# Issuing the staging stores of a transformer layer from ScalarE's DMA queue in place of GpSimd's

### What does this kernel compute?

```python
x = x + 0.5 * ffn(layernorm(x), w_gate_up, w_down)
x = x + attn(layernorm(x), time_decay, time_first, mix_k, mix_v, mix_r, Wk, Wv, Wr, Wo)
x = x + 0.5 * ffn(layernorm(x), w_gate_up, w_down)

def ffn(x, w_gate_up, w_down):        # activations rounded to 8 bits, weights to -1, 0, 1
    a, b = split(bitlinear(x, w_gate_up))          # 2048 -> 2 x 8192
    return bitlinear(silu(a) * b, w_down)          # 8192 -> 2048

def attn(...):                        # shifted = x one step earlier
    k = (x*mk + shifted*(1-mk)) @ Wk.T             # v, r likewise; r = sigmoid(...)
    rwkv = scan over time of (k, v)                # num = e^-w num + e^k v, den likewise
    return (r * rwkv) @ Wo.T
```

### What does the change do?

Four groups of stores move from GpSimd's queue to ScalarE's: the output of the down projection (`x1d`, later `out_cT`; 32 stores), v (`vsp`, 16), the k results (`kvsp`, 64) and the output of the attention (`x2d`, 16), each of 1 MB. ScalarE now waits for the VectorE instruction that fills the buffer, and for the last store on the same semaphore, before it issues. The `zd` and `bounce` stores stay with GpSimd.

```diff
--- before.py
+++ after.py
@@ -744,8 +744,9 @@
                             in0=tmp[:, 0:512], scalar=0.5, in1=RS4(l),
                             op0=ALU.mult, op1=ALU.add))
                         res4_dv[l] = p.cnt["DV"]
-                    p.wait("gpsimd", "DV", p.cnt["DV"])
-                    p.dma("gpsimd", tsem, lambda e, hq=hq, ti=ti, eb=eb:
+                    p.wait("scalar", "DV", p.cnt["DV"])
+                    p.wait("scalar", tsem, p.cnt[tsem])
+                    p.dma("scalar", tsem, lambda e, hq=hq, ti=ti, eb=eb:
                           e.dma_start(out=dst4(hq, ti), in_=rows2[:, eb:eb + 2048]))
 
                 p.wait("vector", "PE", p.cnt["PE"])
@@ -1023,8 +1024,9 @@
                             out=stg[:, t * 512:(t + 1) * 512], in_=pb[b][:]))
                         set_bank_free(b)
                         if t == 3:
-                            p.wait("gpsimd", "DV", p.cnt["DV"])
-                            p.dma("gpsimd", tsem, lambda e, dc=dc, stg=stg:
+                            p.wait("scalar", "DV", p.cnt["DV"])
+                            p.wait("scalar", tsem, p.cnt[tsem])
+                            p.dma("scalar", tsem, lambda e, dc=dc, stg=stg:
                                   e.dma_start(out=vsp[dc], in_=stg[:, 0:2048]))
                     elif evac == "k":
                         rsl = t % 2
@@ -1060,10 +1062,9 @@
                         ev_sg[("kv_dv", rsl)] = p.cnt["DV"]
                         ev_sg[("kdv", (dc * 4 + t) % 2)] = p.cnt["DV"]
                         ksem = f"TS{t + 4 * (dc % 2)}"
-                        p.wait("gpsimd", "AC", acab)
-                        p.wait("gpsimd", "DV", p.cnt["DV"])
-                        p.wait("gpsimd", ksem, p.cnt[ksem])
-                        p.dma("gpsimd", ksem, lambda e, dc=dc, t=t, stg=stg:
+                        p.wait("scalar", "DV", p.cnt["DV"])
+                        p.wait("scalar", ksem, p.cnt[ksem])
+                        p.dma("scalar", ksem, lambda e, dc=dc, t=t, stg=stg:
                               e.dma_start(
                                   out=kvsp[dc][:, t * 2048:(t + 1) * 2048],
                                   in_=stg[:, 0:2048]))
@@ -1151,8 +1152,9 @@
                 set_bank_free(b)
                 x1dv[rsl] = p.cnt["DV"]
                 if t == 3:
-                    p.wait("gpsimd", "DV", p.cnt["DV"])
-                    p.dma("gpsimd", tsem, lambda e, hc=hc, stg=stg: e.dma_start(
+                    p.wait("scalar", "DV", p.cnt["DV"])
+                    p.wait("scalar", tsem, p.cnt[tsem])
+                    p.dma("scalar", tsem, lambda e, hc=hc, stg=stg: e.dma_start(
                         out=x2d[hc], in_=stg[:, 0:2048]))
             wo_pe[hc] = p.cnt["PE"]
         p.barrier()
```

### What does the profiler show before the change?

How to read it: one execution, slowest core, us unless ns; L and a number is a source line. 1 busy time by engine, 2 the same in 40 slices (tenths; PEclk the granted TensorE clock), 3 DMA queues, 4 the chain that set the end, 5 groups by cost and what they waited for, 6 DMA issues and landing times.

```text
span 10010.0 us, 85459 instructions; the slowest of 8 cores (9953.8 to 10010.0 us)
## 1 busy us (share of the span) xinstructions
PE 6961.4 (70%) x31729; PEld 3204.4 (32%) x31729; DVE 4019.5 (40%) x4099; ACT 1055.7 (11%) x1109; POOL 102.4 (1%) x168
## 2 busy tenths in 40 slices
PE   0021999999962488871854333563999999978888
PEld 0010444444420133330321111221444444433333
DVE  0026555555556444316343534336222222253333
ACT  5541000000000000010011111010000000000000
POOL 0000000000000000000000000000000000000000
PEclk9965999999975699985987666765999999989999
DMA  8975333333327766664466333652121212136666
GB/s 294 308 257 180 145 137 144 140 139 147 139 101 243 236 216 219 218 194 152 133 222 221 123 118 124 196 173 103 70 74 70 76 68 76 68 139 214 209 208 196
DMA packets 427382, 1624.92 MB, mean 162 GB/s; under 512 B 43589, under 2 KB 76758, under 8 KB 324566
## 3 DMA queue, kind: packets, MB, share of 16 engines
q1 hardware_dynamic: 270682, 1233.47, 38.1%
q10 hardware_dynamic: 129024, 234.94, 6.2%
q0 software_dynamic: 27264, 151.04, 3.8%
HBM read 1233.36 MB, written 385.91 MB: 162 GB/s over the span
## 4 chain that ended last, share of the span: by engine, by line
PE 57%; DVE 18%; DMA 17%; ACT 4%; issue 2%; SPq 1%; ACTq 1%; DVEq 0%; POOLq 0%; POOL 0%
PE pb L593 17%; PE pb L600 17%; PE pb L719 14%; DMA wbuf<-wgu 4%; DVE tmp L765 3%; PE pb L1011 3%; DMA wbuf<-wr 3%; PE pb L527 2%; PE pb L1132 2%; DMA terndn<-tern 2%; DMA wbuf<-wdn 2%; DMA gsb<-g1d 2%; DMA kvsp<-rows 1%; DVE tmp L769 1%; DVE bfA L772 1%
## 5 line engine op out<-in xcount | busy, mean ns | idle before, releaser
L719 PE MATMUL pb<-bfA,tern 128*128 128x512 bf16 x7936 | 1799.0, 389 | 289.5 <-DVE bfA L772 283.6
L593 PE MATMUL pb<-bfA,tern 128*128 128x512 bf16 x8192 | 1856.6, 380 | 9.1 <-DVE tern L560 9.1
L600 PE MATMUL pb<-bfA,tern 128*128 128x512 bf16 x8192 | 1851.6, 379 | 0.0
L1011 PE MATMUL pb<-bfA,tern 128*128 128x512 bf16 x3072 | 725.9, 400 | 949.4 <-DVE tern L916 847.4
L719 PEld LDWEIGHTS pb<-bfA,tern 128*128 128x128 bf16 x7936 | 785.3, 100 | 1304.8 <-issue 434.0
L600 PEld LDWEIGHTS pb<-bfA,tern 128*128 128x128 bf16 x8192 | 801.6, 98 | 966.5
L593 PEld LDWEIGHTS pb<-bfA,tern 128*128 128x128 bf16 x8192 | 802.7, 98 | 867.8 <-issue 18.7
L534 DVE TENSOR_REDUCE macc<-pb 128x4 f32<-128x512 f32 x512 | 355.0, 693 | 1695.8 <-PE pb L527 1646.6
L1011 PEld LDWEIGHTS pb<-bfA,tern 128*128 128x128 bf16 x3072 | 309.9, 102 | 1366.5 <-issue 1047.9
L615 ACT ACTIVATE tmp<-tmp 128x512 f32<-128x512 f32 x512 | 323.2, 631 | 3450.8 <-DVE tmp L610 3450.8
L738 DVE TENSOR_TENSOR tmp<-pb,bcst 128x512 f32<-128x512 f32 x128 | 88.6, 692 | 1224.7 <-PE pb L719 1211.7
(11 more groups left out here) (129 smaller groups left out, 3499.1 us busy)
## 6 DMA issues: line engine op xcount, KB each, us to landing
tern<-terndn SPq DMA_DIRECT2D x496, 512.0 KB, 4.6
wbuf<-wgu SPq DMA_DIRECT2D x64, 2048.0 KB, 11.3
wbuf<-wdn SPq DMA_DIRECT2D x128, 1024.0 KB, 7.0
wbuf<-wgu SPq DMA_DIRECT2D x128, 1024.0 KB, 9.8
g1d<-gsb ACTq DMA_DIRECT2D x512, 256.0 KB, 2.6
gsb<-g1d SPq DMA_DIRECT2D x128, 1024.0 KB, 5.6
terngu<-tern ACTq DMA_DIRECT2D x128, 512.0 KB, 9.9
tern<-terngu SPq DMA_DIRECT2D x128, 512.0 KB, 4.3
```

The costliest lines, as they stand in the source:

```text
L593: p.op("tensor", lambda e, g=g, t=t, tt=ta, ba=ba: e.matmul(out=pb[ba][:], lhsT=TT(tt)[:, g * 128:(g + 1) * 128], rhs=AR(g)[:, t * 512:(t ...
L600: p.op("tensor", lambda e, g=g, t=t, tt=tb_, bb=bb: e.matmul(out=pb[bb][:], lhsT=TT(tt)[:, g * 128:(g + 1) * 128], rhs=AR(g)[:, t * 512:(t ...
L719: bb=bk: e.matmul(out=pb[bb + l][:], lhsT=TT(sl)[:, ko * 512 + l * 128: ko * 512 + (l + 1) * 128], rhs=AR512(og), start=(og == 0), stop=(o ...
L1011: p.op("tensor", lambda e, g=g, t=t, wsl=wsl, b=b: e.matmul(out=pb[b][:], lhsT=TT(wsl)[:, g * 128:(g + 1) * 128], rhs=AR(g)[:, t * 512:(t ...
```

### How long did it take before?

| what | us |
|---|---|
| two timed runs | 10018.28 and 10336.04 |
| the profiled execution, its own time | 10011.53 |
| the profiled execution, span of its slowest core | 10010.0 |
| PE busy (TensorE matmul) | 6961.4 (70%) |
| DVE busy (VectorE) | 4019.5 (40%) |
| ACT busy (ScalarE) | 1055.7 (11%) |
| POOL busy (GpSimd) | 102.4 (1%) |
| share of the whole chain that ended last: PE, DVE, DMA | 57%, 18%, 17% |

### What was expected?

The k projection was taken as bound by its store chain, not TensorE: 32 x 0.7 = 22 us saved, plus 5 us for other stores, so 10012 - 27 = 9985 us, range 9940 to 10050 us.

### Faster or slower?

Faster: a run takes 0.5% less time than it did.

The changed kernel takes 0.995 of the time of the kernel before, with a 95% interval of 0.9934 to 0.9967: about 50 us of 10,000 (0.005 x 10,000). The lowest times are 9966.31 us against 9994.77 us; the profiled executions took 9959.06 us against 10011.53 us, with spans of 9957.5 us and 10010.0 us on the slowest core.

A forecast was written before the change was run, and what follows sets the result against it.

The forecast's parts named there:

- Where the change acts: Mainly the k projection, whose chain runs through the 1 MB stores in 32 rounds; 22 us to be gained there.
- The hand-over: k projection, last product to store issue: ScalarE begins about 0.1 us after the product; with quicker issue, 0.7 us a round.
- The landing: k projection's stores: bytes, packets and landing times taken as unchanged, with ScalarE only issuing a little faster.
- The other stores: Stores of v, x1d, x2d and output have slack; 5 us given for the last store and the barriers.
- ScalarE's order: k projection: exponentials waiting behind products, under 3 us a tile against the 11.48 us round, should hide behind the store.
- the strongest danger: k projection: the wait does not hide, 1.8 us on half of 64 tiles, 58 us, ending near 10045 us.

### Why was the prediction right, and one term too small?

The main cause of the gain is the round of the two staging buffers in the k projection: exponentials, products, hand-over, 1 MB store, and again. A buffer's round fell from 12.16 us to 10.98 us, and 32 rounds follow each other. The distance from the first k matmul to the first r matmul fell from 491.5 us to 454.8 us, and with the k stores moved alone it was 452.4 us.

- **Where the change acts.** The forecast said that mainly the k projection responds, because its chain runs through the stores while TensorE works 244 us of 386 us. Right: 36.7 us of the 49 us between the summed stage medians lie there, and no other stage moved by more than 4 us. The DMA share rose from 0.75 to 0.82 and the rate from 252 to 271 GB/s, since the same bytes moved in less time.
- **The hand-over.** It was put at 0.6 us for GpSimd and about 0.1 us for ScalarE. Measured means: 0.61 us and 0.10 us, 32 x 0.51 = 16 us. That it counts in full was tested: an extra ScalarE instruction that put 0.76 us in front of each k store of the changed kernel cost 24.2 us in the stage.
- **The landing, the term that was mis-sized.** The forecast took landing times as unchanged beyond a slightly quicker issue, and gave the round 0.7 us in all. Landing, counted from the start of the issue, fell by 0.64 us, from 8.14 us to 7.50 us; only 0.23 us of this is the issue instruction itself (means of 0.58 us and 0.35 us). The other 0.41 us had no place in the forecast. So the round gave 1.18 us and not 0.7 us, and the stage 36.7 us and not 22 us. The gain is about 50 us in all by the ratio, where 27 us were forecast; the time came out inside a range that was wide enough for either.
- **The other stores.** They were given 5 us. Moving the k stores alone gave the same sum of stages within 2 us (9950.4 us and 9948.5 us), so nothing is shown for them. That fits the slack that the forecast gave their buffers; a few microseconds could hide in the movement of untouched stages.
- **ScalarE's order.** The forecast held that exponentials waiting behind the products of the tile before would hide behind the store in flight, and named the opposite as the strongest danger, at 10045 us, on the ground that in one pair of tiles TensorE and not the store released the exponential. It hides: in the changed kernel the next first exponential of a buffer starts 0.15 us after its store has landed, against 0.14 us before, and exponentials to products take 3.23 us against 3.27 us. Two tiles' own work on ScalarE and VectorE, 2 x 3.3 us (the forecast had added up 2.7 us a tile), is less than the 10.98 us round. The ground of the danger was weak as well: in 61 of 62 rounds of the kernel before the exponential starts within 0.3 us of its store's landing, whatever the profile names as releaser.

What stays open is why GpSimd's stores lose more beside loads (0.64 us of landing) than with the stage's loads left out (0.42 us: 4.58 us on one half of the chip against 4.16 us). With a hand-over on ScalarE longer than GpSimd's the landing stayed at 7.38 us, which ties the difference to the queue. Without loads nearly all of it lies ahead of the store's first packet, 1.21 us against 0.81 us from the start of the issue. Beside loads it seems to lie there too: counted in order, 144 packets to a store, the first one comes about 3.1 us after GpSimd's issue and 2.1 us after ScalarE's, waits behind the other buffer's store included, and from there to the landing it is about 5.1 us and 5.3 us. Why ScalarE's stores gain a full microsecond at that point was not isolated.

The Trainium skill, page "DMA: Bandwidth & Descriptors", section "Specifications", puts the first byte at about 1 us by GpSimd's path and about 0.6 us by the path of SyncE and ScalarE. The direction agrees with this case's traces. With the loads left out, the k stores have their first packet about 1.1 us after the start of GpSimd's issue and 0.81 us after ScalarE's (medians), the latter longer than the page's figure.

### What carries over to other kernels?

Ask of each store whether anything waits for its landing. Where two staging buffers alternate and their landing ends the wait, as here, time between the last producer and the landing counts once a round, also with the DMA engines 0.8 busy, so the issuing queue matters (1.18 us a round in this kernel). The 64 stores that had slack by the forecast moved nothing that shows. Putting the store on a compute engine's in-order queue cost nothing here, because that engine's work for one round, waits for the producer included, was shorter than the round: 6.6 us of 10.98 us. Another kernel needs this comparison made anew.

### What did the hardware show besides?

**A store's landing depends on its company.** The same 1 MB store from ScalarE lands in 4.16 us with the k projection's loads left out and in 7.50 us beside them. In the v projection GpSimd's stores land after 6.6 us and ScalarE's after 4.4 us (medians of the cores; 7.6 and 4.1 us on the slowest cores), which looked like the queue's own price; but GpSimd's k stores, with the loads left out, land in 4.58 us. The traces suggest that a small delay pushed the v stores into the load behind them; no run tried that by itself. In the kernel before, GpSimd begins a store at 4796.30 us and SyncE the next weight load at 4797.17 us, 0.87 us later; in the kernel after the distance is 1.27 us. Before, then after:

```profile
4796.30 0.91 POOL L1028 DMA_DIRECT2D vsp<-tmp  x1 [12.90 <-DVE tmp L1022]
4797.17 14.14 SPq L911 DMA_DIRECT2D wbuf<-wv  x2
```

```profile
4793.20 1.23 DVE L917 CAST tern<-wbuf 128x2048 bf16<-128x2048 f32 x1
4793.23 0.33 ACTq L1030 DMA_DIRECT2D vsp<-rows  x1
4794.50 14.14 SPq L912 DMA_DIRECT2D wbuf<-wv  x2
```

**GpSimd's issue waits for VectorE's cast.** The kernel before, timeline of the v projection:

```profile
4795.87 1.23 DVE L916 CAST tern<-wbuf 128x2048 bf16<-128x2048 f32 x1
4796.30 0.91 POOL L1028 DMA_DIRECT2D vsp<-tmp  x1 [12.90 <-DVE tmp L1022]
```

and of the k projection:

```profile
5195.07 1.23 DVE L916 CAST tern<-wbuf 128x2048 bf16<-128x2048 f32 x1
...
5195.57 0.85 POOL L1067 DMA_DIRECT2D kvsp<-rows  x1 [9.64 <-ACT tmp L1043]
```

The issue takes 0.91 and 0.85 us here and ends 0.12 us after the cast does. This is no accident of two rows: on every core 12 of the 16 v issues and 9 or 10 of the 64 k issues take more than 0.6 us, and each of these ends 0.12 us after a cast; the others take 0.53 us. The Trainium skill, page "SBUF — State Buffer", section "SBUF: two separate sides", says that GpSimd can't write a DMA's descriptors while VectorE runs an operation that takes the port pair they share, and that a store from ScalarE's or SyncE's queue is free of this. These traces agree: ScalarE's issue beside the cast takes 0.33 us, as elsewhere. In the k projection the longer issues add 0.05 us to the mean of a store (0.58 us against 0.53 us), so they are a small part of the gain, about 32 x 0.05 = 2 us. In the v projection they are the rule, and GpSimd's v stores have their first packet only 1.44 us after the start of the issue (median), against 0.78 us for ScalarE's.
